# Second attention of a fused decoder layer: energies and skip in one product of 192 moving columns, skip copied out by ScalarE, first attention's sums moved to the score banks

### What is the reference?

```python
x = x + attn(layernorm(x))             # 32 heads, latent keys and values of 4
x = x + xattn(layernorm(x), ctx)       # below, with pcd_up = layernorm(x), pcd_down = ctx
x = x + ffn(layernorm(x))              # x @ W.T + bias + sum of 8 LoRA products

def xattn(pcd_up, pcd_down, Wq, Wk, Wv, Wskip):        # C = 64, n = 512, m = 128
    q = einsum('oc,bcn->bon', Wq, pcd_up)
    k = einsum('oc,bcm->bom', Wk, pcd_down)
    v = einsum('oc,bcm->bom', Wv, pcd_down)
    attention = softmax(einsum('bcn,bcm->bnm', q, k) / sqrt(C))
    return einsum('bnm,bcm->bcn', attention, v) + einsum('oc,bcn->bon', Wskip, pcd_up)
```

### What does the change do?

Energies and skip become one product: `gr` holds the 128 columns of `g` and behind them 64 columns of skip weights. GpSimd makes those in two operations between nmean2 and x0b (`wr`, then `gr`), and VectorE's rmat goes. The 8 products now have 192 moving columns and go into `wide1` and a new two-bank tensor X, which is the old M[1] and M[2]; ScalarE copies the skip from there to SBUF (`sk`) after the exponentials. The maxima are taken in two reductions. The first attention's sums and the turned maxima, which were in M[1] and M[2], go into `wide0`, and the waits follow. The four centerings of the feed-forward weights, done in two halves at two places in one early step, are all done at the first place.

```diff
 def p3_rstd(n, u):                       # GpSimd
                     rstd(ve2[:], mv2[u][:, 1:2], rs2[u][:], "mv2", "ve2", "rs2", n, u)
                     nc.gpsimd.tensor_tensor(nmean2[:], mv2[u][:, 0:1], minus1[:], ALU.mult).then_inc(s["nmean2"], 1)
+                    if has(n, u, 1):
+                        pool.wait_ge(s["xa"], done(n, u, 1))
+                    pool.wait_ge(s["rs2"], done(n, u))
+                    nc.gpsimd.tensor_tensor(wr[:], ws2[:], rs2[u][:].broadcast_to([P, CD]), ALU.mult).then_inc(s["wr"], 1)
+                    pool.wait_ge(s["wr"], done(n, u))
+                    nc.gpsimd.tensor_tensor(gr[:, CM:CM + CD], wr[:], ident2[:], ALU.add).then_inc(s["rmat"], 1)
...
+                def p4_skip(n, u):               # ScalarE, between p4_exp and p3_ctx
+                    act.wait_ge(s["xa"], done(n, u))
+                    for k, half in enumerate((W[1], X)):
+                        ins = nc.scalar.copy(sk[:, 2 * k:2 * k + 2].rearrange("p c b m -> p b c m"), sets(half)[:, :, :, CM:SET])
+                    ins.then_inc(s["sk"], 1)
...
 def p3_ctx(n, u):                        # VectorE
                     if has(n, u, 1) and not has(n, u, 2):
-                        ffn_center((0, 1))
+                        ffn_center(range(DC))
 def p4_max(n, u):
-                    nc.vector.tensor_reduce(mx1[:].rearrange("p b c -> p (b c)"), W[1][:].rearrange("p (c m) -> p c m", m=CM),
-                                            AX_X, ALU.max).then_inc(s["mx1"], 1)
-                def p4_rmat(n, u):
-                    nc.vector.scalar_tensor_tensor(rmat[:], wsbd[:], rs2[u][:], identf[:], ALU.mult, ALU.add).then_inc(s["rmat"], 1)
+                    for k, half in enumerate((W[1], X)):
+                        ins = nc.vector.tensor_reduce(mx1[:, :, 2 * k:2 * k + 2], sets(half)[:, :, :, 0:CM], AX_X, ALU.max)
+                    ins.then_inc(s["mx1"], 1)
 def p4_x2(n, u):
-                    nc.vector.tensor_tensor(x2T[u][:].rearrange("p c t -> p (c t)"), M[1][:],
+                    nc.vector.tensor_tensor(x2T[u][:].rearrange("p c t -> p (c t)"), sk[:].rearrange("p c b k -> p (c b k)"),
                                             pvn[:].rearrange("p c b k -> p (c b k)"), ALU.add).then_inc(s["x2T"], 1)
...
 def p3_ctxT(n, u):                       # TensorE
                     pe.wait_ge(s["ctxn"], done(n, u))
-                    if not last(n, u):
-                        pe.wait_ge(s["mx0T"], done(n, u, -1))
+                    if has(n, u, 1):
+                        pe.wait_ge(s["ex_1"], done(n, u, 1))
+                        pe.wait_ge(s["sk"], done(n, u, 1))
 def p4_energy(n, u):
-                    pe.wait_ge(s["g"], done(n, u))
+                    pe.wait_ge(s["v"], done(n, u))
+                    pe.wait_ge(s["rmat"], done(n, u))
                     for c in range(DC):
                         for b in range(2):
-                            col = b * 512 + c * P
-                            ins = mm(W[1][:, col:col + P], x1c[u][rows, c * P:(c + 1) * P], g[rows, :], start=True, stop=True)
+                            col = b * 512 + (c % 2) * SET
+                            ins = mm((W[1], X)[c // 2][:, col:col + SET], x1c[u][rows, c * P:(c + 1) * P], gr[rows, :],
+                                     start=True, stop=True)
-                def p4_skip(n, u):
-                    pe.wait_ge(s["rmat"], done(n, u))
-                    for c in range(DC):
-                        ins = mm(M[1][:, c * P:(c + 1) * P], x1c[u][:, c * P:(c + 1) * P], rmat[:], start=True, stop=True)
-                    ins.then_inc(s["skip"], 1)
```

More of the change, by code:

```diff
@@ L97, in decoder @@
         wvbd = sb("wvbd", [P, P])
-        wsbd = sb("wsbd", [P, P])
+        ws2 = sb("ws2", [P, CD])
+        ident2 = sb("ident2", [P, CD])
         fw = sb("fw", [P, DC, D])
@@ L145, in decoder @@
         cin = two("cin", [P, CM])
-        g = sb("g", [P, CM])
+        gr = sb("gr", [P, CM + CD])
         v65 = two("v65", [P, 2, CD + 1])
@@ L151, in decoder @@
         pt = sb("pt", [P, 2, D])
-        rmat = sb("rmat", [P, P])
+        wr = sb("wr", [P, CD])
+        sk = sb("sk", [P, DC, 2, CD])
         rden1 = sb("rden1", [P, 2, DC])
@@ L167, in decoder, with sets @@
         W = [es.enter_context(nc.psum_tensor(f"wide{k}", [P, WIDE], F32)) for k in range(2)]
-        M = [es.enter_context(nc.psum_tensor(f"bank{k}", [P, 512], F32)) for k in range(4)]
+        X = es.enter_context(nc.psum_tensor("pair", [P, WIDE], F32))
+        bank0, bank3 = [es.enter_context(nc.psum_tensor(f"bank{k}", [P, 512], F32)) for k in (0, 3)]
+        M = [bank0, X[:, 0:512], X[:, 512:1024], bank3]
+        SET = CM + CD
+        def sets(half):
+            return half[:].rearrange("p (b m) -> p b m", b=2)[:, :, 0:2 * SET].rearrange("p b (c m) -> p b c m", m=SET)
         names = """ld_wqd ld_qk ld_attn ld_vu ld_vo ld_x ld_ffn bq_one zeros halves masks1 masks2 identf ident w13p
@@ L176, in decoder @@
         pv0 pvs pvT rden0 ctxn ctxTa ctxTb ctx_lo ctx_hi
-        o x1 st2 mv2 ve2 rs2 nmean2 x1c gv g v xa mx1 nmx1 ex_0 ex_1 pT e1 rmat skip pv1 rden1 pvn x2T
+        o x1 st2 mv2 ve2 rs2 nmean2 x1c gv g v xa mx1 nmx1 ex_0 ex_1 pT e1 wr rmat sk pv1 rden1 pvn x2T
         x2 st3 mv3 ve3 rs3 x2s ffn x2b y ffn_half y_half"""
@@ L439, in p3_rstd @@
                     if has(n, u, 2):
-                        pool.wait_ge(s["rmat"], done(n, u, 2))
                         pool.wait_ge(s["g"], done(n, u, 2))
@@ L445, in p3_rstd @@
                     nc.gpsimd.tensor_tensor(nmean2[:], mv2[u][:, 0:1], minus1[:], ALU.mult).then_inc(s["nmean2"], 1)
+                    if has(n, u, 1):
+                        pool.wait_ge(s["xa"], done(n, u, 1))
+                    else:
+                        pool.wait_ge(s["xw"], 1)
+                    pool.wait_ge(s["rs2"], done(n, u))
+                    nc.gpsimd.tensor_tensor(wr[:], ws2[:], rs2[u][:].broadcast_to([P, CD]), ALU.mult).then_inc(s["wr"], 1)
+                    pool.wait_ge(s["wr"], done(n, u))
+                    nc.gpsimd.tensor_tensor(gr[:, CM:CM + CD], wr[:], ident2[:], ALU.add).then_inc(s["rmat"], 1)
                 def p4_nmax(n, u):
@@ L518, in out_weights @@
                     nc.scalar.copy(wvbd[q_, q_], M[1][q_, 64:128])
-                    fin = nc.scalar.copy(wsbd[q_, q_], M[1][q_, 128:192])
-                fin.then_inc(s["xw"], 1)
+                    nc.scalar.copy(ident2[q_, :], identf[q_, q_])
+                nc.scalar.copy(ws2[:], M[1][:, 128:192]).then_inc(s["xw"], 1)
                 act.wait_ge(s["mout_ps"], 1)
@@ L583, in p2_max @@
                         act.wait_ge(m_out[u], nth(n - 1, 1))
-                    nc.scalar.copy(mx0T[u][:], M[2][:].bitcast(BF16)[0:2 * NPART * HP, 0:P]).then_inc(s["mx0T"], 1)
+                    nc.scalar.copy(mx0T[u][:], W[0][:].bitcast(BF16)[0:2 * NPART * HP, 0:P]).then_inc(s["mx0T"], 1)
                     if has(n, u, 1) and not has(n, u, 2):
@@ L610, in p4_gv @@
                         act.wait_ge(s["xa"], done(n, u, 1))
-                    nc.scalar.activation(g[:], M[2][:, 0:CM], ACT.Copy, scale=rs2[u][:]).then_inc(s["g"], 1)
+                    nc.scalar.activation(gr[:, 0:CM], M[2][:, 0:CM], ACT.Copy, scale=rs2[u][:]).then_inc(s["g"], 1)
                     if has(n, u, 2):
@@ L614, in p4_gv @@
                     nc.scalar.copy(v65[u][:, :, 0:CD], M[2][:, CM:CM + P].rearrange("p (b c) -> p b c", b=2)).then_inc(s["v"], 1)
+                def p4_skip(n, u):
+                    act.wait_ge(s["xa"], done(n, u))
+                    if has(n, u, 1):
+                        act.wait_ge(s["x2T"], done(n, u, 1))
+                    for k, half in enumerate((W[1], X)):
+                        ins = nc.scalar.copy(sk[:, 2 * k:2 * k + 2].rearrange("p c b m -> p b c m"), sets(half)[:, :, :, CM:SET])
+                    ins.then_inc(s["sk"], 1)
                 def p4_exp(n, u, b):
@@ L621, in p4_exp @@
                     for c in range(DC):
-                        fin = nc.scalar.activation(ex[:, b, c * P:(c + 1) * P], W[1][:, b * 512 + c * P:b * 512 + (c + 1) * P], ACT.Exp,
+                        fin = nc.scalar.activation(ex[:, b, c * P:(c + 1) * P], sets((W[1], X)[c // 2])[:, b, c % 2, 0:CM], ACT.Exp,
                                                    bias=nmx1[:, b, c:c + 1], scale=float(CD) ** -0.5)
@@ L629, in p3_center @@
                     if has(n, u, 2):
-                        act.wait_ge(s["skip"], done(n, u, 2))
                         act.wait_ge(s["xa"], done(n, u, 2))
@@ L670, in step @@
                     p4_exp(n[4], r, 1)
+                if n[4] is not None:
+                    p4_skip(n[4], r)
                 if n[3] is not None:
@@ L683, in _ @@
         def _(dve):
-            for tile in (half36, half2, kq, wvbd, wsbd):
+            for tile in (half36, half2, kq, wvbd):
                 nc.vector.memset(tile[:], 0.0)
@@ L768, in p3_ctx @@
```

(46 more changed lines are left out.)

### Where does the old version spend its time?

How to read it: one execution, slowest core, us unless ns; L and a number is a source line. 1 busy time by engine, 2 the same in 40 slices (tenths; PEclk the granted TensorE clock), 3 DMA queues, 4 the chain that set the end, 5 groups by cost and what they waited for, 6 DMA issues and landing times.

```text
span 317.5 us, 7815 instructions
## 1 busy us (share of the span) xinstructions
PE 281.1 (89%) x2581; PEld 179.0 (56%) x2581; DVE 191.9 (60%) x388; ACT 152.5 (48%) x369; POOL 128.2 (40%) x342
## 2 busy tenths in 40 slices
PE   4597487687989999999999999999999999989785
PEld 3444264435657566666666665656565756555554
DVE  5204323547868586858686867676767666655533
ACT  2211133352646555656565646474747473645340
POOL 5302404240726362627272727272727272412122
PEclk9999589999999999999999999999999999999999
DMA  5961312021121313131322222222222212010000
GB/s 117 190 204 24 89 33 44 24 69 33 52 81 43 89 44 92 44 89 46 88 51 79 52 79 54 76 54 76 54 76 57 75 26 76 14 44 0 35 33 33
DMA packets 31401, 20.13 MB, mean 63 GB/s; under 512 B 22429, under 2 KB 24750, under 8 KB 31378
## 3 DMA queue, kind: packets, MB, share of 16 engines
q1 hardware_dynamic: 28770, 18.25, 22.1%
q10 hardware_dynamic: 2608, 1.58, 1.8%
HBM read 13.67 MB, written 6.16 MB: 62 GB/s over the span
## 4 chain that ended last, share of the span: by engine, by line
PE 43%; POOL 8%; issue 8%; DVE 8%; ACT 6%; ACTq 1%; POOLq 0%; DVEq 0%
PE bank L1180 17%; PE bank L1076 4%; PE bank L1107 4%; PE wide L1139 3%; ACT p L594 3%; DVE st L799 3%; DVE x L797 3%; PE bank L990 2%; PE bank L1083 2%; PE bank L1097 2%; POOL qr L399 2%; POOL qcp L403 2%; POOL qcp L401 2%; POOL ctile L408 1%; PE wide L1189 1%
## 5 line engine op out<-in xcount | busy, mean ns | idle before, releaser
L1180 PE MATMUL bank<-weff,x2T 128*128 128x512 f32 x120 | 60.9, 612 | 0.8 <-ACT x2s L647 0.8
L761 DVE TENSOR_REDUCE mx<-wide 128x16 f32<-128x1024 f32 x32 | 39.2, 1224 | 18.9 <-PE wide L1029 18.4
L375 POOL TENSOR_TENSOR ve<-mv,epsc 128x1 f32<-128x1 f32 x32 | 6.1, 191 | 95.5 <-DVE mv L804 95.5
L594 ACT ACTIVATE p<-wide,zero 128x1024 f32<-128x1024 f32 x32 | 35.8, 1120 | 13.1 <-PE wide L1058 13.1
L622 ACT ACTIVATE ex<-wide,nmx 128x128 f32<-128x128 f32 x128 | 34.5, 376 | 1.8 <-POOL nmx L452 1.8
L1180 PEld LDWEIGHTS bank<-weff,x2T 128*128 128x128 f32 x120 | 19.6, 191 | 21.1 <-issue 19.9
L632 ACT ACTIVATE x1c<-x,nmean 128x512 f32<-128x512 f32 x16 | 11.6, 723 | 39.7 <-POOL nmean L445 39.7
L391 POOL TENSOR_TENSOR x0b<-xin,cvec 128x512 f32<-128x512 f32 x16 | 20.3, 1271 | 13.6 <-DVE cvec L714 13.6
L797 DVE TENSOR_TENSOR x<-bank,x0b 128x512 f32<-128x512 f32 x16 | 11.1, 692 | 23.5 <-PE bank L1107 23.5
L465 POOL TENSOR_TENSOR x2b<-x2s,fbias 128x512 f32<-128x512 f32 x16 | 20.4, 1276 | 8.2 <-ACT x2s L647 8.2
L789 DVE COPY pvs<-bank 128x512 f32<-128x512 f32 x16 | 11.1, 691 | 19.6 <-PE bank L1076 19.6
(11 more groups left out here) (148 smaller groups left out, 560.5 us busy)
## 6 DMA issues: line engine op xcount, KB each, us to landing
qst<-q_scr SPq DMA_DIRECT2D x96, 48.0 KB
out_y<-y SPq DMA_DIRECT2D x15, 256.0 KB, 2.0
xin<-in_x SPq DMA_DIRECT2D x14, 256.0 KB, 2.6
q_scr<-qpart SPq DMA_DIRECT2D x16, 96.0 KB, 2.0
wo<-in_L_attn_Wo SPq DMA_DIRECT2D x1, 1024.0 KB, 7.2
fw<-in_L_ffn_W SPq DMA_DIRECT2D x1, 1024.0 KB
cin<-in_ctx ACTq DMA_DIRECT2D x16, 64.0 KB, 2.2
xin<-in_x ACTq DMA_DIRECT2D x2, 256.0 KB, 2.9
```

The source lines that it names most:

```text
L594: nc.scalar.activation(p0[:, cols], W[k][:], ACT.Exp, bias=zero[:], scale=float(LAT) ** -0.5).then_inc(s[f"e0_{k}"], 1)
L761: nc.vector.tensor_reduce(mx0[u][:, :, half], W[k][:].rearrange("p (b h c) -> p b h c", b=2, c=S), AX_X, ALU.max)\
L1180: ins = mm(M[3][:, 0:D], x2T[u][:, c, :], weff[:, c], start=(c == 0), stop=(c == DC - 1))
```

### How fast was the old version?

| what | value |
|---|---|
| time, median of 3 runs | 320.47 us |
| profiled execution, its time and span | 319.6 us, 317.5 us |
| TensorE matmul busy | 281.1 us (89%) |
| VectorE, ScalarE, GpSimd busy | 191.9, 152.5, 128.2 us |
| one pair in the middle (from `x1` at 172.44 us to `x1` at 187.94 us) | 15.50 us |
| GpSimd operation on 8, 32, 132, 512 elements (lines 452, 429, 399, 391) | 0.20, 0.25, 0.44, 1.27 us |
| VectorE on 512 elements from PSUM and from SBUF (lines 797, 742) | 0.69, 0.54 us |
| ScalarE copy of 128 and 512 elements from PSUM (lines 602, 550) | 0.26, 0.59 us |

### What was predicted before the run?

TensorE looked like the bound, with a chain through VectorE ending nearly together. 0.3 us over 13 pairs gives 4 us, centering 1.3 us once, the ends about cancel: about 5 us slower, 325.3 us, range 319.0 to 329.5.

### Did it help?

The kernel now needs 5.0% more time.

The changed kernel takes 335.92 us (median of 4 runs, 334.67 to 337.94) against 320.29 us for the kernel before on the same chip: a ratio of 1.0496, 95% interval 1.0441 to 1.0551. It is 15.6 us slower.

The account below looks back on a forecast made before the run.

Parts of the forecast that it names:

- TensorE's saving would not be on the path: TensorE's order, each pair: about 0.8 us saved, almost none expected to shorten the time, as TensorE waits for VectorE's maxima instead.
- The sum of x2T gains about 0.1 us by reading SBUF: VectorE's sum of skip and second attention's scaled values: about 0.1 us faster because it reads the skip from SBUF.
- x0b 0.7 us later: GpSimd's order: two added operations delay x0b, then xin's load, maxima and pvs; about 0.4 us per pair, taken as 0.3.
- the new copies of the skip ahead of ctxT: ScalarE: exponentials and new skip copies, 0.7 us, come late for ctxT by about as much as pvs, about 0.4 us.
- The longer energies: TensorE's products of 192 columns: some 0.2 to 0.4 us added per pair, set against 1.1 us of skip products removed.
- The centering, 1.3 us once: Feed-forward weights: centering all four chunks ahead of the first reciprocals costs 1.3 us once.
- The ends of the pipeline about cancel: First and last steps of the pipeline: gains and losses there were taken to about cancel.

### Why was the prediction wrong?

The prediction was 325.3 us, 5 us slower; the kernel became 15.6 us slower, 335.9 against 320.3 us. No single cause explains the loss. The main ones are TensorE's clock in the last steps and the place of x0b (GpSimd's residual bias) in GpSimd's order. In the profiled spans the ten middle pairs lost 5.7 us, 4.4 us of it by where x0b stood; the last three steps lost 7.9 us, most of it by TensorE's clock (5.9 us came back where the same steps ran at full clock); the fill, up to the second x1, lost 2.9 us. By medians: moving x0b alone to right after x1 brought 335.9 down to 330.7 us; putting pvn (the scaled values that x2T adds) in PSUM and splitting the centering again as well, to 327.1 us; adding TensorE work that nobody reads to that, to 325.0 us. The rest, 5.2 us above the kernel before, stays with the change.

**TensorE's saving would not be on the path: right.** The prediction said that TensorE would wait for VectorE's maxima instead. It did, 0.98 us a pair. The plainest evidence: the changed kernel took 16.22 us a pair, and 16.22 us with four extra products per pair put back in the skip's place.

**"The sum of x2T gains about 0.1 us by reading SBUF": the step that failed first.** x2T took 1.33 to 1.50 us in the first 13 of its 16 executions, and 0.69 us in the last three, where no x0b ran. In the pair shown it ended 0.55 us after x0b did, nearly as if it had begun only then: it stood still while GpSimd's operation ran, and TensorE waited for it 0.53 us a pair. With one of its inputs put into PSUM it took 0.69 us beside the same x0b, and a pair went from 16.22 to 15.93 us. The prediction took the price of an operation with one SBUF input and didn't ask what ran on GpSimd at that moment; it had itself counted x0b as 0.7 us later. The Trainium skill, SBUF — State Buffer, section "Who interferes with whom", says that a VectorE instruction with two SBUF inputs contends with a GpSimd instruction that reads SBUF, and that the order of issue decides which of the two is held up. The trace agrees, in both directions: where x2T began first, in a last step, GpSimd's nmean2, one element per partition, took 0.73 us instead of 0.19.

**x0b 0.7 us later makes the load of xin (the next input), the maxima and pvs (VectorE's copy of the first attention's sums) late, 0.3 to 0.4 us a pair: the mechanism was right, the size too large.** x0b came 0.69 us later after x1. Put alone on the kernel before, that cost 0.16 us a pair. In the changed kernel it was hidden behind the standstill of x2T: pvs had 0.57 us to spare. It showed once x2T had an input in PSUM (15.93 us a pair, pvs without slack), and moving x0b early instead took both away (15.78). The part of the term that put the new copies of the skip ahead of ctxT did not show: in the pair shown they ended at 190.46 us, ahead of VectorE's ctxn, which ctxT (TensorE's turn of the first attention's result) needs too, at 190.86.

**The longer energies were counted as TensorE time off the path: wrong by a little.** They hold TensorE 1.50 us instead of 1.09. TensorE's wait for the maxima comes ahead of them, so it can't swallow this; 0.13 us a pair stayed when the other causes were gone, and the trace puts it there.

**The centering, 1.3 us once: right in place, too small in effect.** The second x1 came 2.9 us later. TensorE waited 2.04 us instead of 0.85 for VectorE ahead of ctxT, and then ran the fill's next products at the lower clock: three groups of them took 4.00 us instead of 2.27. With the centering split again, x0b early and pvn in PSUM, the second x1 was back to within 0.4 us. With the centering alone split it was 1.65 us earlier and not 2.9, as the clock then fell at another place of the fill.

**"The ends of the pipeline about cancel": the step that failed by most.** The prediction put this term at nothing without a reason. The last three steps took 7.9 us more, at granted clocks of 0.90, 0.90 and 0.93 where all were 1.00. In these steps fewer phases run, TensorE waits for others, and the skip products had been filling part of that time. Without them TensorE stands idle longer ahead of the energies (1.57 us instead of 0.69 in the step before the last), and part of the products then runs at 1.2 GHz. With the other waits removed (x0b early, pvn in PSUM, centering split) these steps still took 58.7 us; with four products per pair that nobody reads put back, and nothing else, 52.8 us at full clock. That is 5.9 us in the profiled runs, of which the one with the extra products was the fastest of its four; by the medians the two kernels differ by 2.1 us. That the loss goes with the clock, and not with the extra products as such, is seen in the last step: at full clock it took 23.0 us with them and 23.2 us in a kernel without them, and at 0.81 to 0.93 it took 24.3 to 27.7 us.

Which idle time brings the clock down is not shown. In the kernel before with only x0b later, 1.71 us of idle time instead of 1.41 ahead of the last energies was followed by eight feed-forward records in 6.12 us instead of 3.70. In the changed kernel 2.97 us at the same place was followed by the same records at full speed, 3.70 us, and the fall came with the very last products, 5.18 us instead of 3.62. The Trainium skill, TensorE: Matmul & The Clock Gate, Part 1, describes a gate that halves the array's clock by how busy it has lately been; the rows agree with the two levels, as two products of the fill that took 1.02 us at full clock took 1.83 us at the lower one.

What stays open: the 5.2 us left are of medians, and the profiled run, the fastest of its four, has 4.3 us left in its span. Of these the trace puts about 1.3 us down to the energies, 1.3 us to one pair that waited for a slow write to memory, 1.4 us to the last steps at full clock and 0.4 us to the fill. Why the other runs of that kernel take up to 2.5 us longer wasn't followed.

### What carries over to other kernels?

Before a VectorE sum is given two SBUF inputs, look in the timeline at what GpSimd runs at that moment, and at what the same change moves there; one operand left in PSUM, or another place in GpSimd's order, avoided the standstill here. TensorE work taken out where TensorE doesn't set the pace bought nothing, and at the ends of the pipeline it cost time here, as TensorE stood idle longer and then ran part of its products at half its clock: look at the granted clock by stretch, not at its mean over the span. When one cause is removed and the gain is smaller than its size, look for the next wait that had been hidden behind it.

### What did the runs show of the hardware that was not expected?

- A VectorE sum of 128x512 in float32 with both inputs in SBUF took 0.69 us alone and 1.33 to 1.50 us when it began during a GpSimd sum of 1.27 us, which wasn't slowed; the other way round, a GpSimd operation of one element per partition took up to 0.73 us instead of 0.19.
- Eight TensorE products of 192 columns, two at a time on the halves of the rows, took 1.50 us, of 128 columns 1.09 us: half as many columns again cost 38% more.
- Products that nobody reads made a kernel 2.1 us faster (327.11 to 325.03 us): in the profiled runs TensorE's granted clock in the last three steps was 1.00 with them and 0.87 to 0.90 without. In another kernel they left the last step at 0.93.
- The clock did not follow the length of one idle time: in the last step it fell just behind the energies that came after 1.71 us in one kernel, and stayed full for the energies and the eight products after 2.97 us in another.
